# Early loads for the last layer, a third context product ahead of a branch, and the keys between two query halves

### Which function is being tuned?

```python
x = x + L0_xattn(ctx, layernorm(x), ctx)          # softmax over 512 columns, per batch
# L0_ffn
dots = softmax(x @ centroids.T / 0.1)
hits = dots > 0.01
cluster_sel = any(hits, axis=0)                    # over the tokens of all batches
out = where(any(hits, axis=1)[:, None] & cluster_sel[assignments][None, :], x @ weight.T + bias, 0)
# L1_xattn: latents = layernorm(x), 32 query heads, 8 key heads, width 128
kv = concatenate([context, latents], axis=1)
q, k, v = latents @ Wq, kv @ Wk, kv @ Wv
q, k = rms_norm(q, q_norm_w), rms_norm(k, k_norm_w)
out = softmax(q @ k.T / sqrt(128)) @ v @ Wo
...
# L3_ffn, the quantised one
w = (imatrix - zeros) * scales                     # for gate, up and down, in groups of 128
return (silu(x @ w_gate) * (x @ w_up)) @ w_down
```

### What was edited?

Three things. GpSimd issues the first three loads of the last layer's weights when the first scores of layer 0's last batch (ahead of the branch) are done, not when its rows are turned. Context product 4 moves from behind the branch to ahead of it. In group 0 of the second attention the key and value product stands between the two halves of the query, and the normalising step of VectorE is a step of its own that stays behind both. The ring's order follows: context piece 4 is now the seventh piece, the second half of the first query the tenth.

```diff
-              ("own_rows", 0), ("context", 2), ("context", 3)]
+              ("own_rows", 0), ("context", 2), ("context", 3), ("context", 4)]
...
-        pool.wait_ge(s_x2t, 1)
+        pool.wait_ge(s_score, steps(1).stop - KT + 1)
         beside.beside_gpsimd(pool)
...
             beside.context_tensor(pe, 2, again=True)
-            beside.context_tensor(pe, 3, again=True).then_inc(s_again, 1)
+            beside.context_tensor(pe, 3, again=True)
+            beside.context_tensor(pe, 4, again=True).then_inc(s_again, 1)
...
-        used = (m.s_turned, turned(layer)) if g in (2, 3) else (s_pair, g // 2 + 1) if g % 2 else next_half(m)
+        used = (m.s_turned, turned(layer)) if g in (2, 3, 4) else (s_pair, g // 2 + 1) if g % 2 else next_half(m)
...
-        schedule = [*take(1), ("context_squares", 0), *schedule, ("context_scale", 0), ("context", 4), ("context", 5), *take(2)]
+        schedule = [*take(1), ("context_squares", 0), ("q_first", 0), ("kv", 0), ("q", 0), ("use_q", 0), ("norm", 0), ("context_scale", 0),
+                    ("context", 5), *take(2)]
...
-        if not again and g != 2:
+        if not again and g not in (2, 4):
             last.then_inc(s_pair if g % 2 else m.s_half, 1)
...
         def kv(g):
+            if rotary or g:
+                norm(g)
+
+        def norm(g):
             if rotary:
```

More of the change, by code:

```diff
@@ L1130, in heads @@
             ve.tensor_copy(o[:, :, :, :].rearrange("p h b r -> p b h r"), src).then_inc(s_oc, 1)
-        run(ph.schedule, dict(use_q=use_q, kv=kv, scores=scores, heads=heads, take_keys=lambda pair: take_keys(ve, pair),
+        run(ph.schedule, dict(use_q=use_q, kv=kv, norm=norm, scores=scores, heads=heads, take_keys=lambda pair: take_keys(ve, pair),
                               early=lambda _: beside.vector_early(ve, order), **beside.steps_vector(ve, order)))
```

### What did one profiled run look like?

How to read it: one execution, slowest core, us unless ns; L and a number is a source line. 1 busy time by engine, 2 the same in 40 slices (tenths; PEclk the granted TensorE clock), 3 DMA queues, 4 the chain that set the end, 5 groups by cost and what they waited for, 6 DMA issues and landing times.

```text
span 424.6 us, 5313 instructions; the slowest of 8 cores (400.6 to 424.6 us)
## 1 busy us (share of the span) xinstructions
PE 366.6 (86%) x1749; PEld 239.2 (56%) x1749; DVE 217.7 (51%) x653; ACT 135.8 (32%) x382; POOL 101.8 (24%) x136
## 2 busy tenths in 40 slices
PE   0799969889999999985898999999877963799986
PEld 0598546566666566533455555555446732578764
DVE  6647732355344533515533234435286787347884
ACT  2453202333332332210012112112426820366771
POOL 3300200022101000000022111111135870068772
PEclk9789977888888888886888999999998995569997
DMA  7980799788999965642464987767665500000000
GB/s 211 244 278 8 144 199 285 246 191 214 241 248 206 288 184 174 187 128 70 148 198 131 232 263 239 208 209 226 188 201 139 183 0 0 2 0 5 2 2 25
DMA packets 21610, 67.35 MB, mean 159 GB/s; under 512 B 3002, under 2 KB 3898, under 8 KB 21576
## 3 DMA queue, kind: packets, MB, share of 16 engines
q1 hardware_dynamic: 18864, 60.59, 47.5%
q0 software_dynamic: 1904, 5.51, 8.5%
q10 hardware_dynamic: 808, 0.84, 0.8%
HBM read 72.17 MB, written 0.26 MB: 171 GB/s over the span
## 4 chain that ended last, share of the span: by engine, by line
PE 78%; DVE 9%; POOL 5%; ACT 4%; issue 3%; DMA 1%; DVEq 0%; ACTq 0%
PE bank L1143 15%; PE bank L1256 14%; PE bank L1170 6%; PE bank L1835 5%; PE bank L1245 5%; PE bank L1215 4%; POOL sb_weights_low L230 3%; PE bank L899 3%; PE bank L707 3%; PE bank L1849 2%; PE bank L1821 2%; PE bank L1183 2%; PE bank L1229 1%; PE bank L1337 1%; PE bank L55 1%
## 5 line engine op out<-in xcount | busy, mean ns | idle before, releaser
L1143 PE MATMUL bank<-sb_weights,sb_x_normed_turned 128*128 128x512 f32 x128 | 69.9, 681 | 1.9 <-ACT sb_x_normed_turned L313 1.4
L1256 PE MATMUL bank<-sb_weights,sb_heads 128*128 128x512 f32 x128 | 64.0, 647 | 0.8 <-DVE sb_heads L1130 0.8
L928 POOL TENSOR_TENSOR sb_probs<-sb_probs,sb_a_rtotal 128x256 f32<-128x256 f32 (+1 forms) x16 | 10.8, 676 | 148.6 <-DVE sb_a_rtotal L1121 148.6
L1256 PEld LDWEIGHTS bank<-sb_weights,sb_heads 128*128 128x128 f32 x128 | 25.1, 206 | 27.3 <-issue 26.0
L1143 PEld LDWEIGHTS bank<-sb_weights,sb_x_normed_turned 128*128 128x128 f32 x128 | 25.5, 217 | 25.0 <-issue 21.9
L999 ACT ACTIVATE sb_qT<-bank 128x512 f32<-128x512 f32 x16 | 9.6, 597 | 78.5 <-PE bank L1183 78.5
L230 POOL TENSOR_TENSOR sb_weights_low<-sb_weights,sb_weights_high 128x384 fp32r<-128x384 f32 (+2 forms) x18 | 27.9, 1580 | 15.9 <-ACT sb_weights_high L222 15.9
L1130 DVE COPY sb_heads<-bank 128x512 f32<-128x512 f32 x16 | 11.1, 692 | 38.8 <-PE bank L1245 38.8
L1769 DVE SCALAR_TENSOR_TENSOR sb_f_gate_up<-bank,sb_f_scales,sb_f_gate_up 128x128 f32<-128x128 f32 x56 | 19.4, 346 | 15.5 <-ACT sb_f_gate_up L1714 9.5
L1835 PE MATMUL bank<-sb_f_x_part,sb_f_w 128*128 128x128 bf16 x336 | 24.8, 239 | 0.0
L1835 PEld LDWEIGHTS bank<-sb_f_x_part,sb_f_w 128*128 128x128 bf16 x336 | 22.6, 108 | 2.4 <-issue 1.8
(11 more groups left out here) (272 smaller groups left out, 693.6 us busy)
## 6 DMA issues: line engine op xcount, KB each, us to landing
sb_weights<-in_a_w SPq DMA_DIRECT2D x88, 512.0 KB, 5.1
sb_f_w<-in_f_w POOLq DMA_DIRECT2D x7, 768.0 KB, 12.8
sb_weights<-in_f_down SPq DMA_DIRECT2D x5, 512.0 KB, 5.5
sb_weights<-in_f_gate SPq DMA_DIRECT2D x4, 512.0 KB, 4.4
sb_weights<-in_f_up SPq DMA_DIRECT2D x4, 512.0 KB, 5.1
sb_weights<-in_c_w SPq DMA_DIRECT2D x2, 512.0 KB, 10.2
sb_weights<-in_r_w SPq DMA_DIRECT2D x2, 512.0 KB, 4.0
sb_l_x_twice<-in_x SPq DMA_DIRECT2D x3, 256.0 KB, 4.5
```

Of the source, the lines that this page charges most:

```text
L1143: last = pe.matmul(q_ps[g][:, :], m.xT[:, k, :], w[:, i * D:(i + 1) * D], start=(k == 0), stop=(k == KT - 1))
L1256: last = pe.matmul(y_ps[:, :], o[:, h, :, :].rearrange("p b r -> p (b r)"), w[:, c], start=(g == 0 and h == 0), stop=(g == G - 1 and h == ...
```

### How long did it take before?

| what | value |
|---|---|
| time, median of 3 runs | 428.45 us (428.01 to 432.35) |
| the profiled execution | 426.42 us, span of its slowest core 424.6 us (core 2) |
| TensorE busy | 366.6 us, 86% of the span |
| chain that ended last, by engine | TensorE 78%, VectorE 9%, GpSimd 5%, ScalarE 4%, issue 3%, DMA 1% |
| context products (line 899), 0 to 7 | 64 matmuls of 128x256 on the chain and off it, 17.6 us |
| first of the three early loads of the last layer issued | 43.59 us |
| median time from issue to landing, last layer's loads | 12.8 us |

### Did it help?

The kernel now needs 5.6% less time.

| | kernel before | whole change |
|---|---|---|
| time, median of 6 runs each | 428.44 us (426.08 to 432.35) | 405.53 us (403.47 to 406.04) |
| profiled execution, slowest core's span | 426.42 us, 424.6 us | 405.89 us, 404.1 us |
| granted clock, mean of that core | 0.862 | 0.932 |

The ratio is taken over fast runs alone, so it is not quite that of the two medians: 0.9443, with an interval from 0.9406 to 0.9479, so 5.6% faster and far outside the range. Two things of different kinds make it up. Each of the six runs of the kernel before took over 426 us, with six of eight cores at 0.81 of the clock for a long stretch in the one that was profiled. On three other chips the same kernel mostly takes 410 to 416 us, and went over 428 us in one of 25, none of 13 and two of 7 executions.

The account below looks back on a forecast made before the run. The prediction took TensorE to bound the kernel where the change acts, except at the branch. It summed 1.8 - 1.8 + 1.3 = 1.3 us gained, giving 427.1 us, range 424.6 to 429.4 us.

Parts of the forecast that it names:

- The base: Whole kernel: the time before the change, 428.45 us, from which a gain of 1.3 us led to 427.1 us.
- The early loads shorten the branch: At the branch: if code fetching waits behind these loads, the idle 3.7 us before the transposes shrinks by 1.3 us.
- What idle costs: At the branch: TensorE idles 3.7 us before the transposes, put down to the flag's reading and the branch.
- The context product only moves: Around the branch: 1.8 us saved behind it, 1.8 us paid ahead (from nothing to 2.7 us), so about zero.
- The key product between the query halves is worth nothing: Group 0 behind the branch: same sum of matmuls, squares end 0.3 to 0.6 us later, nothing added.
- The normalising that I thought hidden: Group 0: some 4.2 us plus 0.7 us, ending about when TensorE finishes context 5 and group 1's query.
- The strongest way to the other side: Branch delay stays whole behind three slow products, 2.7 us paid for 1.8 us saved, squares 0.6 us late: 430.0 us.

### Why was the prediction wrong?

The main cause of the measured outcome, 428.44 to 405.53 us, is the granted clock of the kernel before: six of its eight cores ran at 0.81 of the clock for some 160 us (from about 74 to 234 us on the slowest), and that cost 14.3 of the 20.5 us by which the two profiled spans differ. It was sized inside one execution: two cores of the same program passed the turn of the second attention's first query at 78.91 and 78.61 us and ended at 424.6 us (0.81) and 410.3 us (1.00). Of the other 6.2 us, 5.0 us are the code's, won at the branch over which the engines skip the code for more tiles: from the start of the context products ahead of it to the turn of that query took 24.56 us before and 19.54 us after. The last 1.3 us are spread between cores. Where the kernel before had no such stretch, on another chip, the whole change took 405.06 us beside 412.26 us, so the code is worth 5 to 7 us.

- *The base: 428.45 us was taken as what the code needs.* This is the step that failed. The range of 424.6 to 429.4 us was built around it, and I took the clock of 0.79 between 120 and 206 us as fixed. The cores' spans on the page (400.6 to 424.6 us) said otherwise: one core already ran this code in 400.6 us, at a mean clock of 0.957. On two other chips the kernel before took 413.3 and 412.26 us. Whether the change itself keeps the clock up is open. None of its ten executions on two chips took over 406.3 us, and six of them were on the chip where the kernel before took over 426 us in all of its six; but near relatives had it on a third chip (the early loads alone in two of five, loads with context product in four of six), where the whole change was not run.
- *The early loads shorten the branch by 1.3 us of its 3.7 us.* The mechanism was right and the size was wrong. With the loads alone moved the kernel took 407.79 us where it had taken 413.3 us: 5.5 us. The DMA engines fell from 1.04 busy at the branch to 0.47 on its slowest core and the transposes came 5.54 us after the products' start instead of 7.8 to 9.7 us. What these loads held up at the branch, as long as they were issued just ahead of it, was by all signs the fetching of code, as the prediction supposed: the first two packets of one code queue started 5.1 to 6.3 us after the products' start in the kernel before and 1.9 to 2.4 us after it in the whole change. On the slowest core it was 2.0 us with the loads alone moved and 5.1 us with everything moved but the loads. The Trainium skill, "Runtime: NRT & Kernel Launch", Instruction fetch mechanics, says that a taken branch out of the fetched code waits for a DMA fetch of the target. The trace agrees as far as the packets' times go; that these packets hold the branch's target is argued from them and not shown.
- *What idle costs was counted as its own length.* It also halved the clock for what followed. In the kernel before, 0.57 of the clock was granted between 62 and 70 us on the core that later ran at 1.00; in the whole change it was 1.00 on the slowest core, which had no idle. From the transposes to the turn of the query it took 16.46 us before and 12.42 us after. With the same products behind the branch, but the loads issued later and the clock at 1.00, it took 13.50 us. So of the 4.0 us some 3.0 us are the clock. No term of the sum stood for it.
- *The context product only moves: 1.8 us saved behind the branch, 1.8 us paid ahead.* Behind the branch it saved 1.4 us (13.50 us from the transposes to the turn with the product there, 12.09 us without it, both at full clock). Ahead of it a third product added 1.7 us on the slowest cores (7.12 us for three, 5.40 us for two), not up to 2.7 us, as the rate of 5.40 us for two was taken where the clock was at half for part of the time; at full clock two took 3.72 us. Moved alone it won 1.0 us (412.3 beside 413.3 us, ratio 0.9943 to 0.9996). With the early loads it also fills the rest of the wait: five of eight cores had a half-clock stretch behind the transposes with the loads alone, none with the product moved as well.
- *The key product between the query halves is worth nothing.* Right within what times can tell: alone 412.8 us beside 413.3 us, within its interval. But the normalising that I thought hidden is on the chain in the kernel after, 0.5 us of idle ahead of the turned query, and at full clock the turn comes 0.3 us later than without the keys' move (12.41 and 12.09 us from the transposes).
- *The strongest way to the other side, 430.0 us,* would have needed the branch's delay to stay whole behind three products. With the loads where they were, the whole rest of the change still took 412.16 us beside 413.3 us, so it was too dark even there.

### What carries over to other kernels?

Look at the spans and clocks of all cores before taking a time as the base: if some cores of the same program end 14 us earlier at a higher granted clock, part of the time is not the code's, and a change may seem to win or lose it. Keep large transfers out of the queues when every engine is about to branch, and put them where the queues are idle, not just elsewhere: moving the same loads behind the branch won nothing (411.94 beside 412.26 us). Price idle of TensorE with the work behind it, which may start at half clock.

### What did the runs show of the hardware?

The Trainium skill, "TensorE: Matmul & The Clock Gate", Part 1, has a peak-current limit at 13/16 of the clock for a whole die while three of its cores run dense matmuls. The level agrees (0.81). That it takes a whole die and lasts as long as the load does not: here the measurement decides.
- It also comes short. With the loads alone, on a chip where the kernel before took 413.3 us, it lasted 15.2 us on cores 4 to 7 and 5.7 to 8.0 us on cores 0 to 3, from 67 to 71 us on.
- It lies between the two levels of 1.2 GHz (0.50) and 2.4 GHz (1.00), and costs less than it seems: between 120 and 160 us TensorE had 135 matmul records at 0.81 and 151 at 1.00, 11% fewer at a clock 19% lower; at 1.00 it waits for part of the time (38.28 of 40 us busy).
- Idle is not the only thing that stands before a half-clock stretch. On cores 2, 4 and 5 of the kernel before the granted clock was 0.50 for some 3 us from 54 to 55 us on, in the middle of context products 2 and 3, which took 5.4 us there and 3.72 us on the other five cores. TensorE had been busy for 12.50 of the 13 us before (core 2, 40 to 53 us).
- The same code at the branch took from 7.8 to 9.7 us on the eight cores of one execution, products' start to transposes, with the DMA engines full, and 4.6 to 7.3 us in the two runs of the kernel with the early loads alone, with the DMA engines 0.24 to 0.48 busy. The delay isn't a fixed price of the branch, and the code packets come later when the queues are full.
